# Moving most of the expert routing from the opening of the kernel into the two passes of the first head

### What is the reference?

```python
def _get_sel_gate(x, w, route_scale):
    logits = jnp.einsum('bsd,ed->bse', x, w).astype(jnp.float32)
    raw = logits.reshape(x.shape[0], x.shape[1], H, E)
    probs = jax.nn.sigmoid(raw)
    vals, idx = jax.lax.top_k(probs, K)
    vals = vals / jnp.clip(vals.sum(-1, keepdims=True), 1e-09)
    vals = vals * route_scale
    gate = (jax.nn.one_hot(idx, E, dtype=vals.dtype) * vals[..., None]).sum(-2)
    return gate
...
gate_v = _get_sel_gate(x, sel_v_w, rs)
gate_o = _get_sel_gate(x, sel_o_w, rs)
q = jnp.einsum('bsd,hpd->bhsp', x, q_w.reshape(H, P, D))
k = jnp.einsum('bsd,hpd->bhsp', x, k_w.reshape(H, P, D))
xv = jnp.einsum('bsd,hedp->bshep', x, v_w.reshape(H, E, D, P))
v = jnp.einsum('bshep,bshe->bhsp', xv, gate_v)
att = jax.nn.softmax(jnp.einsum('bhqp,bhkp->bhqk', q, k) * SCALE, axis=-1)
ctx = jnp.einsum('bhqk,bhkp->bqhp', att, v)
weighted = ctx[:, :, :, None, :] * gate_o[..., None]
out = jnp.einsum('bshep,hepd->bsd', weighted, o_w.reshape(H, E, P, D))
```

### Which lines change?

The opening block now computes only the value gates of batch 0 (`first_gates`), before VectorE's splits of y of batch 1. The value gates of batch 1 and the output gates of both batches are opened and settled in steps of one or two instructions in pass 0 of head 0 (`gate_chores`), the places, slots and tile experts in pass 1 (`slot_chores`, `count_rows`, `place_rows`), and GpSimd's share of it in `route_rows` ahead of its loop. The query and key weights of head 0 are rounded from SBUF in the opening. In the loop the rounding of value and output weights moves from the steps u = 4 to 7 to the steps 8, 10, 13 and 14, and that of query and key weights from step 10 to the end of the pass. Buffers are laid out anew so that the routing data outlives the opening block.

```diff
+                act.wait_ge(a_out, count(("qk", 2 * DC - 1, 0)))
+                nc.scalar.activation(wqk_hi[:].rearrange("p w c n -> p (w c) n"), wqkT[:, :, 0:P],
+                                     ACT.Copy).then_inc(qk_hi_split, 1)
...
-                NGB = NGR // B
-                ranks = rank[:, :].unsqueeze(1).to_broadcast([P, NGB, E])
-                for n, b in enumerate((0, 0, 1, 1)):
-                    pool.wait_ge(hit_found, n + 1)
-                    ties = hit[:, b * NGB:(b + 1) * NGB, :]
-                    nc.gpsimd.tensor_tensor(ties, ties, ranks, ALU.mult).then_inc(hit_ranked, 1)
-                spread_gates(nc.gpsimd, pool, 0)
-                split_qk(pool, 0)
+                pool.wait_ge(qk_hi_split, 1)
+                nc.gpsimd.tensor_tensor(wqk_lo[:].rearrange("p w c n -> p (w c) n"), wqkT[:, :, 0:P],
+                                        f32(wqk_hi[:].rearrange("p w c n -> p (w c) n")),
+                                        ALU.subtract).then_inc(qk_split, 1)
...
+                def lowest(top, one):
+                    step(v.tensor_tensor(hit_v0[:], hit_v0[:], rank_b, ALU.mult))
+                    step(v.tensor_reduce(top[:, :], hit_v0[:], AX.X, ALU.max))
+                    step(v.tensor_tensor(one[:], rank_b, wide(top[:, :]), ALU.is_equal))
+                def first_gates():
+                    p1, p2 = (t[:, :] for t in least_v0)
+                    dve.wait_ge(log_out, GB)
+                    step(v.tensor_scalar(odds_v0[:], odds_v0[:], 1.0, MAX_ODDS, ALU.add, ALU.min))
+                    step(v.tensor_reduce(p1, odds_v0[:], AX.X, ALU.min))
+                    step(v.tensor_tensor(hit_v0[:], odds_v0[:], wide(p1), ALU.is_equal))
+                    lowest(best_v0, first_v0)
+                    step(v.scalar_tensor_tensor(out=flat3(odds_v0), in0=flat3(first_v0), scalar=CHOSEN,
+                                                in1=flat3(odds_v0), op0=ALU.mult, op1=ALU.add))
+                    step(v.tensor_reduce(p2, odds_v0[:], AX.X, ALU.min))
+                    step(v.tensor_tensor(hit_v0[:], odds_v0[:], wide(p2), ALU.is_equal))
+                    lowest(best_v0, second_v0)
+                    v.reciprocal(p1, p1).then_inc(share_done, 1)
+                    v.reciprocal(p2, p2).then_inc(share_done, 1)
+                    dve.wait_ge(share_done, 2)
+                    tot = total_v0[:, :]
                     step(v.tensor_tensor(tot, p1, p2, ALU.add))
                     step(v.tensor_scalar(tot, tot, MIN_GATE_SUM, None, ALU.max))
                     step(v.reciprocal(tot, tot))
                     step(v.tensor_scalar(tot, tot, route[:, 0:1], None, ALU.mult))
                     v.tensor_tensor(p1, p1, tot, ALU.mult).then_inc(share_done, 1)
                     v.tensor_tensor(p2, p2, tot, ALU.mult).then_inc(share_done, 1)
...
                 head = units.index(("log", GB - 1, 0))
                 for unit in units[:head]:
                     if unit[0] in SPLIT:
                         split(unit)
                 dve.wait_ge(rank_ready, E)
-                likeliest(0)
+                dve.wait_ge(route_in, 16)
+                first_gates()
                 for unit in units[head:]:
                     if unit[0] in SPLIT:
                         split(unit)
...
-        ROUND_FROM = 4
+        ROUNDS = {8: 0, 10: 1, 13: 2, 14: 3}
...
                     if h == 0 and b == 0:
                         pool.wait_ge(cleared, 32)
+                        pool.wait_ge(slots_ready, 1)
                     for t in range(TB):
                         if t % GT == 0:
...
+                def choose(b):
+                    rows_b = slice(b * NGB, (b + 1) * NGB)
+                    pool.wait_ge(one_hot["o", b], 1)
+                    fo, so = (t[:, rows_b, :].rearrange("p (t h) e -> p h e t", h=H) for t in (first_o, second_o))
+                    nc.gpsimd.tensor_tensor(
+                        chosen.rearrange("p (h e t) -> p h e t", h=H, e=E)[:, :, :, b * TB:(b + 1) * TB],
+                        fo, so, ALU.add).then_inc(chosen_done, 1)
+                def scales(b):
+                    pool.wait_ge(share_ready, 2 * b + 2)
+                    for i, share in enumerate(least_o):
+                        nc.gpsimd.tensor_copy(
+                            share_o[:, i, :, b * TB:(b + 1) * TB],
+                            share[:, b * NGB:(b + 1) * NGB].rearrange("p (t h) -> p h t", h=H)).then_inc(last_step, 1)
+                def route_rows():
+                    for n, (key, r) in enumerate(RANKED):
+                        o, h, one, least = gate_tiles(key, r)
+                        pool.wait_ge(hit_found, n + 1)
+                        nc.gpsimd.tensor_tensor(h, h, rank[:, :].unsqueeze(1).to_broadcast([P, NGB, E]),
+                                                ALU.mult).then_inc(hit_ranked, 1)
+                    pool.wait_ge(share_v, 2)
+                    shares = [t[:, :].unsqueeze(2).to_broadcast([P, NGB, E]) for t in least_v]
+                    nc.gpsimd.tensor_tensor(first_v[:], first_v[:], shares[0], ALU.mult).then_inc(spread_v, 1)
+                    nc.gpsimd.tensor_tensor(second_v[:], second_v[:], shares[1], ALU.mult).then_inc(spread_v, 1)
+                    pool.wait_ge(spread_v, 2)
+                    nc.gpsimd.tensor_tensor(gates_v[:, TB:NT].rearrange("p t h e -> p (t h) e"), first_v[:],
+                                            second_v[:], ALU.add).then_inc(spread_v, 1)
+                    pool.wait_ge(spread_v, 3)
+                    scales(0)
+                    for b in range(B):
+                        choose(b)
+                    scales(1)
+                    pool.wait_ge(region_ready, 1)
+                    for half in range(2):
+                        cols = slice(half * BANK, (half + 1) * BANK)
+                        groups_of = slice(half * H * E // 2, (half + 1) * H * E // 2)
+                        tiles = place[:, cols].rearrange("p (g t) -> p g t", t=NT)
+                        pool.wait_ge(place_step, half + 1)
+                        nc.gpsimd.tensor_tensor(tiles, tiles, region[:, groups_of].unsqueeze(2).to_broadcast(
+                            [P, H * E // 2, NT]), ALU.add).then_inc(placed, 1)
+                    pool.wait_ge(placed, 2)
+                    for i, (one, out) in enumerate(((first_o, odds_o), (second_o, hit_o))):
+                        for b in range(B):
+                            where = place.rearrange("p (h e t) -> p t h e", h=H, e=E)[:, b * TB:(b + 1) * TB]
+                            pick, mine = (t[:, b * NGB:(b + 1) * NGB, :].rearrange("p (t h) e -> p t h e", h=H)
+                                          for t in (out, one))
...
+                def count_rows(weights):
+                    if weights == 0:
+                        pe.wait_ge(behind_ready, 1)
+                        pe.wait_ge(chosen_done, B)
+                    for half in range(2):
+                        if weights == 0:
+                            pe.wait_ge(turn_done, TURNS + half + 1)
+                        else:
+                            pe.wait_ge(place_read, half + 1)
+                        nc.tensor.matmul(count_bank(half), (all_ones, behind)[weights][:, :],
+                                         chosen[:, half * BANK:(half + 1) * BANK],
+                                         start=True, stop=True).then_inc(counted, 1)
...
                         if b == 0:
                             pe.wait_ge(qk_split, h + 1)
                         project(h, b)
+                        if (h, b) == (0, 1):
+                            count_rows(0)
                         if b == 0:
                             pe.wait_ge(v_split, h * PC + PC)
                         for kind, t in interleaved:
+                            if (h, b, kind, t) == (0, 1, "scores", 1):
+                                pe.wait_ge(place_step, 2)
                             {"values": values, "scores": scores}[kind](h, b, t)
+                            if (h, b, kind, t) == (0, 1, "values", 0):
+                                count_rows(1)
                         if mine:
                             experts = experts_of(mine[:NGB2])
...
                                 split_values(h, b, 3)
-                            if u - ROUND_FROM in range(PC):
-                                if b == 1 and h < H - 1:
-                                    round_v(h + 1, u - ROUND_FROM)
-                                elif b == 0 and h > 0:
-                                    round_o(h - 1, u - ROUND_FROM)
-                            if u == ROUND_FROM + PC + 2 and b == 1 and h < H - 1:
-                                round_qk(h + 1)
+                            if u in ROUNDS and b == 1 and h < H - 1:
+                                round_v(h + 1, ROUNDS[u])
+                            if u in ROUNDS and b == 0 and h > 0:
+                                round_o(h - 1, ROUNDS[u])
```

(186 more changed lines are left out.)

201 lines of the change are left out of this document (99 added, 102 removed).

### What does the profiler show before the change?

One profiled execution on the slowest core, in us unless ns is written; L12 is line 12 of the kernel. 1 busy time (PEld: TensorE's weight loads), 2 busy tenths in 40 slices (PEclk: granted clock), 3 DMA queues, 4 the chain that ended last, 5 costly groups with the idle time before them and its releaser, 6 DMA issues. The chain is left out here.

```text
span 1408.6 us, 19895 instructions
## 1 busy us (share of the span) xinstructions
PE 1306.7 (93%) x6922; PEld 1086.2 (77%) x6922; DVE 987.0 (70%) x2013; ACT 677.1 (48%) x1353; POOL 752.4 (53%) x631
## 2 busy tenths in 40 slices
PE   8149999999999999999999999999999898968898
PEld 7138888888888888888888888878888786756788
DVE  4867676767677777767676767686768575769852
ACT  4005463636464645454555545454546453435442
POOL 3400414323566667576757685767576888843300
PEclk9669999999999999999999999999999999987899
DMA  6133011322554456354726372637263965020000
GB/s 182 53 95 92 29 40 53 90 83 70 141 135 98 108 132 171 62 134 106 191 42 168 73 195 38 176 64 200 32 174 71 267 99 90 5 71 1 16 16 30
DMA packets 166373, 137.14 MB, mean 97 GB/s; under 512 B 12644, under 2 KB 161412, under 8 KB 166276
## 3 DMA queue, kind: packets, MB, share of 16 engines
q1 hardware_dynamic: 126852, 91.81, 21.3%
q0 software_dynamic: 39424, 44.07, 17.7%
HBM read 74.98 MB, written 60.82 MB: 96 GB/s over the span
## 5 line engine op out<-in xcount | busy, mean ns | idle before, releaser
L908 POOL DMA_INDIRECT acc<-out_sorted,slot x224 | 347.0, 1549 | 66.4 <-issue 64.4
L1354 DVE SCALAR_TENSOR_TENSOR part_v<-pair,gates_v,part_v 128x128 f32<-128x128 f32 x768 | 216.7, 343 | 137.6 <-ACT part_v L1198 137.6
L894 POOL DMA_INDIRECT ctx_sorted<-rows,slot x224 | 218.0, 973 | 151.9 <-DVE rows L1416 86.4
L1380 DVE TENSOR_TENSOR attnT_lo<-turn,attnT_hi 128x512 fp32r<-128x512 f32 x256 | 174.3, 688 | 61.8 <-ACT attnT_hi L1222 61.5
L1198 ACT ACTIVATE part_v<-pair,gates_v 128x128 f32<-128x128 f32 x256 | 81.8, 364 | 275.2 <-PE pair L988 275.2
L1222 ACT ACTIVATE attnT_hi<-turn 128x512 fp32r<-128x512 f32 x256 | 151.6, 599 | 79.3 <-PE turn L1032 76.9
L988 PE MATMUL pair<-wv_lo,yT_hi 128*128 128x512 f32 x512 | 162.3, 398 | 0.0
L988 PE MATMUL pair<-wv_hi,yT_hi 128*128 128x512 f32 x512 | 161.9, 397 | 0.0
L1032 PEld LDWEIGHTS turn<-ident,attn 128*128 128x128 f32 x1024 | 124.4, 140 | 47.7 <-DVE attnT_lo L1380 20.0
L988 PE MATMUL pair<-wv_hi,yT_lo 128*128 128x512 f32 x512 | 161.0, 395 | 0.0
L1032 PE MATMUL turn<-ident,attn 128*128 128x128 f32 x1024 | 152.3, 274 | 7.5 <-DVE attnT_lo L1380 6.6
(11 more groups left out here) (290 smaller groups left out, 2940.5 us busy)
## 6 DMA issues: line engine op xcount, KB each, us to landing
out_sorted<-attn SPq DMA_DIRECT2D x70, 512.0 KB
sorted_ctx<-ctx_sorted SPq DMA_DIRECT2D x70, 256.0 KB
raw<-in_L_ffn_v_w_dram SPq DMA_DIRECT2D x16, 512.0 KB, 5.5
raw<-in_L_ffn_o_w_dram SPq DMA_DIRECT2D x8, 1024.0 KB
ctx_sorted<-zeros SPq DMA_DIRECT2D x2, 2560.0 KB, 13.0
ctx_sorted<-rows,slot POOLq DMA_INDIRECT x224
acc<-out_sorted,slot POOLq DMA_INDIRECT x224, 3.9
acc<-in_x_dram SPq DMA_DIRECT2D x4, 512.0 KB, 5.9
```

Source lines behind the costliest of these rows:

```text
L894: nc.gpsimd.indirect_dma_start(out=ctx_sorted[h % 2], out_offset=bass.IndirectOffsetOnAxis(ap=slot[:, s, h, b * TB + t:b * TB + t + 1], ax ...
L908: nc.gpsimd.indirect_dma_start(out=acc[:, n, :], out_offset=None, in_=out_sorted[h % 2], in_offset=bass.IndirectOffsetOnAxis(ap=slot[:, s, ...
L1354: ins = nc.vector.scalar_tensor_tensor(out=part_v[:, n % RING, j, :], in0=value_banks(t)[:, e * P:(e + 1) * P], scalar=gates_v[:, n, h, e: ...
L1380: nc.vector.tensor_tensor(attnT_lo[:, u % PT, :], bank_of(turn, n), f32(attnT_hi[:, u % PT, :]), ALU.subtract).then_inc(turn_done, 1)
```

### What were the times without the change?

| | |
|---|---|
| median of three runs | 1410.59 us (1410.16 to 1412.09) |
| the profiled execution, its time | 1410.4 us |
| its span | 1408.6 us |
| TensorE busy | 1306.7 us, 93% of the span |
| VectorE busy | 987.0 us, 70% |
| ScalarE busy | 677.1 us, 48% |
| GpSimd busy | 752.4 us, 53% |
| mean granted clock of TensorE | 0.962 of full speed |

### What was expected?

It took TensorE to bound the passes and one VectorE chain the opening; 41 us gained there less 25 us given back, mostly in head 0, made 16 us gained: 1394.5 us, range 1380 to 1407 us.

### Did it help?

Slower: a run takes 2.2% more time than it did.

The changed kernel takes 1439.82 us (median of five runs, 1439.21 to 1443.66), the kernel before 1410.59 us. The ratio is 1.0215, with a 95% interval of 1.0199 to 1.0232: about 29 us slower, where 16 us of gain were forecast.

The account below looks back on a forecast made before the run.

Parts of the forecast that it names:

- the moved roundings elsewhere: plus 0 to 2 us: Rounding weights later in the passes, apart from head 1's wait for query weights: plus 0 to 2 us, taken as 1.
- The opening, said to be 41 us shorter: Before head 0: only batch 0's value gates stay in VectorE's chain, so head 0 starts about 41 us earlier.
- The chain of the first gates on VectorE: Opening: batch 0's value gates take an estimated 13 us on VectorE, ending near 39 us.
- its last part ran until 56.4 us, not 48: Opening: TensorE's splits of y of batch 1, two log units and two transposes last until about 48 us.
- Pass 0 (head 0, batch 0), said to be 11 us longer: Some 36 small steps, about 24 us of VectorE: plus 8 us, and plus 3 us in the turns and at the end.
- VectorE sets the pace there: Pass 0: three steps a tile lift VectorE's 3.1 us to 5.1 us or so, against a tile every 4.2 us.
- Pass 1 (head 0, batch 1) with the start of head 1, said to be 13 us longer: Counting matmuls and scores waiting for places: plus 10 us in all; head 1 waiting for query weights: plus 3 us.
- waiting for the places: Pass 1: scores of tile 1 wait for the places, part of plus 10 us together with the counting matmuls.
- the query weights of head 1: Start of head 1: it waits for its query weights, which are now rounded last, plus 3 us.
- counting matmuls: Pass 1 gains them: near 4 us for both sets at full clock, within the plus 10 us.
- The routing in small steps inside head 0: Routing moved from the opening into head 0's passes; whole change forecast as 41 less 25, 16 us gained.
- The rival named as the strongest: Passes: small steps wait for GpSimd or each other, TensorE behind them; 45 us lost for 41 gained, 1414 us; slower 0.05.

### Why was the prediction wrong?

The main cause of the slower kernel is the later rounding of the output weights in the passes of batch 0. SyncE issues its transfers in one fixed order: the load of the next value weights waits until the output weights are split, and two loads of sorted rows stand behind it. Their issue moved from 401.9 to 413.7 us in the first pass of head 2 (which itself began 2.6 us later), and TensorE, which needed the fourth group at 417.3 us, could go on at 420.0 us. In the whole kernel it stood for sorted rows ten times, 27.7 us in all (4.1 us before); with these two loads put ahead of that load of weights, and nothing else altered, the kernel took 1412.3 instead of 1439.8 us.

Rounding the output weights early again is not enough by itself: the kernel then took 1441.7 us. The late rounding of the value, query and key weights makes GpSimd late, its splits of the output weights then follow each other without a wait, and a VectorE sum stood 6.26 us behind them in five passes. With the value, query and key weights alone put back it took 1441.3 us, with the same wait for sorted rows as the changed kernel.

- **The step that failed: "the moved roundings elsewhere: plus 0 to 2 us".** This is the term for rounding the value, output, query and key weights some steps later in each pass. By the starts of the passes heads 1 to 7 lost 33.2 us, and with all roundings put back the kernel took 1405.1 us, 34.7 us less. No working was given for the term. It did not follow who waits for the end of the split: a buffer's next load, and what stands behind that load in the same queue. The issues of the kernel before show the order plainly (value weights at 400.90 us, right at the end of the split at 400.83 us, rows at 401.94 us).
- **The longer waits cost more than themselves.** After a wait of 3.9 us in the first pass of head 5 the granted clock was 0.57 of full speed for the next 4 us, and that pass lost 5.5 us. The waits of 2.7 to 2.8 us in heads 2 to 4 cost their passes 2.7 to 2.9 us. The two rows are of the changed kernel.

```profile
838.00:842.00 4.00, 0.28 (x3) 0.28 (x4) 1.09 (x2) 0.00 (x0) 3.39 (x3) 1.00 1.18 286
842.00:846.00 4.00, 4.00 (x24) 4.00 (x23) 1.39 (x2) 1.37 (x3) 3.25 (x3) 0.57 1.17 272
```

- **The opening, said to be 41 us shorter, was 34.2 us shorter.** The chain of the first gates on VectorE was right in kind and took 16.5 us (25.34 to 41.83), not 13. While GpSimd rounded and split the value weights (23.6 to 35.0 us), some of VectorE's steps were slower: the step that strikes out the chosen expert took 1.65 us there and 0.68 us in pass 0. These rows are VectorE's in the changed kernel.

```profile
30.58 1.65 DVE L493 SCALAR_TENSOR_TENSOR odds_v<-first_v,odds_v 128x512 f32<-128x512 f32 x1
...
120.38 0.68 DVE L1392 SCALAR_TENSOR_TENSOR odds_o<-first_o,odds_o 128x512 f32<-128x512 f32 x1
```

  TensorE therefore stood 10.4 us inside the opening, and the granted clock was 0.50 from 40 to 60 us, so that its last part ran until 56.4 us, not 48.
- **Pass 0 (head 0, batch 0), said to be 11 us longer, was 8.6 us longer.** VectorE sets the pace there, as forecast: its idle time for a tile fell from 1.2 us to under 0.1. But most tiles came every 4.5 to 4.8 us, not every 5.1.
- **Pass 1 (head 0, batch 1) with the start of head 1, said to be 13 us longer, was 22.2 us longer.** The named costs are there: 3.9 us of waiting for the places, 2.5 us for the query weights of head 1, and 3.8 us of counting matmuls. What was left out is the end of pass 0: the last routing steps run alone on VectorE behind the last transposed block, and TensorE stood 6.5 us for the rows behind them. The granted clock fell as well (0.89 to 0.93 of full speed between 100 and 180 us, where the kernel before had 1.00). The single parts of the remaining 5.5 us were not measured apart.
- **What held.** The routing in small steps inside head 0 is worth less than the opening gains, but not nothing: with the roundings in their old places the kernel took 1405.1 us against 1410.1 us, ratio 0.9964 (0.9952 to 0.9977). That is 5 us; the forecast had 16 us in all, and by its own terms 17 us for this part.
- **The rival named as the strongest was not what happened.** It had the small routing steps hold up TensorE until the passes lost 45 us; the two passes of head 0 lost 31.

### What carries over to other kernels?

When a step is moved, follow its end and not only its own time: who reuses its buffer, which transfer waits for that, and which transfers stand behind it in the same queue. A transfer that waits for a late event goes behind those that are ready. And a test that puts one half of a change back can show nothing although that half is the cause: here the other half held a wait of its own, of about the same size. One half put back gave 1441.7 us and the other 1441.3 us, against 1439.8 us with none; only both together (1405.1 us), or the order of the loads itself (1412.3 us), told the truth.

### What did the runs show of the hardware?

- A VectorE sum with two SBUF inputs did not get in between four splits that GpSimd ran back to back, and stood for all of them: 6.26 us instead of 0.28 us, five times each in the two kernels that rounded the output weights early and the value, query and key weights late; each time it ended 0.15 to 0.16 us behind them. In the kernel before the same sum met the same splits in seven passes and took 0.79 us each time: it ended 0.15 us behind the third split, while GpSimd waited for ScalarE's rounding for the fourth. There each split took 1.3 us. Where the sum stood, the roundings were done when the first split began; each split took 1.8 us, and its record begins 0.6 us before the end of the one ahead. These rows are of the kernel before.

```profile
533.12 5.27 POOL L869 TENSOR_TENSOR wo_lo<-raw,wo_hi 128x512 fp32r<-128x512 f32 x4 [9.47 <-ACT wo_hi L1229]
...
536.31 0.79 DVE L1363 TENSOR_TENSOR val<-part_v 128x128 f32<-128x128 f32 x1
```

  In the opening of the changed kernel VectorE's steps did get in while GpSimd split the value weights and took 0.6 to 1.65 us each. What makes the difference was not tested.
- Small VectorE steps are stretched too. The scaling of 128x16 gates at the end of pass 0 took 1.64 us while GpSimd built the choices; in the first passes of the kernel before it took 0.17 to 0.18 us. Both rows are of the changed kernel.

```profile
133.07 4.32 POOL L866 TENSOR_TENSOR chosen<-first_o,second_o 128x512 f32<-128x512 f32 x2
...
133.89 1.64 DVE L1581 TENSOR_TENSOR gate_rows<-share_o,row_inv 128x16 f32<-128x16 f32 x1
```
